# Expert attention: one two-bank region for a head's value products, two shared banks for the other jobs

### What does this kernel compute?

```python
def _gate(x, Wsel):
    s = jax.nn.sigmoid(jnp.einsum('bsd,hed->bhse', x, Wsel))
    _, idx = jax.lax.top_k(s, K)
    mask = jax.nn.one_hot(idx, E, dtype=s.dtype).sum(-2)
    return s * mask

def _moe_attn(x, Wq, Wk, Wv, Wo, Wsel_v, Wsel_o):
    q = _rope(jnp.einsum('bsd,hdp->bhsp', x, Wq))
    k = _rope(jnp.einsum('bsd,hdp->bhsp', x, Wk))
    gv = _gate(x, Wsel_v)
    v = jnp.einsum('bsd,bhse,hedp->bhsp', x, gv, Wv)
    att = jax.nn.softmax(jnp.einsum('bhsp,bhtp->bhst', q, k) / np.sqrt(P), axis=-1)
    o = jnp.einsum('bhst,bhtp->bhsp', att, v)
    go = _gate(x, Wsel_o)
    return jnp.einsum('bhsp,bhse,hepd->bsd', o, go, Wo)
```

### What does the change do?

The four shared banks become two, and the other two banks become one region of 1024 floats for the values of one head, both halves of the tokens. One gating instruction reads that region. The second head's values move behind the extra jobs of the step. The banks that the other jobs take now alternate between two.

```diff
-        shared = [bank(f"shared{n}") for n in range(4)]
+        shared = [bank(f"shared{n}") for n in range(2)]
+        value_ps = ctx.enter_context(nc.psum_tensor("b_values", [P, ST * E * DH], F32))
...
-            values_of = [("v", g + 1, k, st) for k in range(2) for st in range(ST)] if g + 1 < STEPS else []
-            turned = [("qkT", g + 2, 0, 0)] if g + 2 < STEPS else []
-            order += values_of[0:2] + turned + values_of[2:4] + extra_jobs(g)
+            order += ([("qkT", g + 2, 0, 0)] if g + 2 < STEPS else []) + extra_jobs(g)
...
-            eng.wait_ge(jobs_free[number[name] % 4], number[name] // 4 + 1)
-            return number[name] % 4
+            eng.wait_ge(jobs_free[number[name] % 2], number[name] // 2 + 1)
+            return number[name] % 2
...
-                wait_read(pool, "v", g, k, 1)
+                pool.wait_ge(value_read, 2 * g + k + 1)
...
-                b = wait_done(dve, "v", g, k, st)
+                dve.wait_ge(value_done, 2 * g + k + 1)
                 gv = gate[:, i % 2, 0].rearrange("p (t h e) -> p t h e", t=ST, e=E)
-                nc.vector.tensor_tensor(mixed[:, k, st], shared[b][:].rearrange("p (e d) -> p e d", e=E),
-                                        gv[:, st, h, :].unsqueeze(2).broadcast_to([P, E, DH]), ALU.mult)\
-                    .then_inc(jobs_free[b], 1)
+                nc.vector.tensor_tensor(mixed[:, k], value_ps[:].rearrange("p (t e d) -> p t e d", t=ST, e=E),
+                                        gv[:, :, h, :].unsqueeze(3).broadcast_to([P, ST, E, DH]), ALU.mult)\
+                    .then_inc(value_read, 1)
...
                 if ahead:
                     row_max(g + 1)
-                    mix(g + 1, 0, 0)
+                    mix(g + 1, 0)
                 between(g, 0)
-                if ahead:
-                    mix(g + 1, 0, 1)
                 if g + 2 < STEPS:
                     job_low(qk_parts(g + 2), "qkT", g + 2, 0, 0)
-                if ahead:
-                    mix(g + 1, 1, 0)
                 between(g, 1)
                 if ahead:
-                    mix(g + 1, 1, 1)
+                    mix(g + 1, 1)
                 between(g, 2)
...
-            def values(g, k, st):
+            def values(g, k):
                 i, h = g // PAIRS, 2 * (g % PAIRS) + k
-                token_rows(i, st, lambda a, c: w_cols[:, a, h, c, OV:OQ], "v", g, k, st)
+                if g > 0 or k > 0:
+                    pe.wait_ge(value_read, 2 * g + k)
+                for st in range(ST):
+                    mm = token_rows(i, st, lambda a, c: w_cols[:, a, h, c, OV:OQ],
+                                    value_ps[:, st * E * DH:(st + 1) * E * DH])
+                mm.then_inc(value_done, 1)
...
                 if g + 1 < STEPS:
                     scores(g + 1)
-                    values(g + 1, 0, 0)
-                    values(g + 1, 0, 1)
+                    values(g + 1, 0)
                 if g + 2 < STEPS:
                     turn_qk(g + 2)
-                if g + 1 < STEPS:
-                    values(g + 1, 1, 0)
-                    values(g + 1, 1, 1)
                 for name in extra_jobs(g):
                     extra(*name)
+                if g + 1 < STEPS:
+                    values(g + 1, 1)
                 weigh_values(g)
```

More of the change, by code:

```diff
@@ L766, in phase_expert_attention @@
         order += [("sel", 0, 0, 0), ("qkT", 0, 0, 0), ("qkT", 1, 0, 0)]
-        order += [("p", 0, 2, 0), ("p", 0, 2, 1), ("p", 0, 3, 0)] + [("v", 0, k, st) for k in range(2) for st in range(ST)]
+        order += [("p", 0, 2, 0), ("p", 0, 2, 1), ("p", 0, 3, 0)]
         for g in range(STEPS):
-            values_of = [("v", g + 1, k, st) for k in range(2) for st in range(ST)] if g + 1 < STEPS else []
-            turned = [("qkT", g + 2, 0, 0)] if g + 2 < STEPS else []
-            order += values_of[0:2] + turned + values_of[2:4] + extra_jobs(g)
+            order += ([("qkT", g + 2, 0, 0)] if g + 2 < STEPS else []) + extra_jobs(g)
         number = {name: n for n, name in enumerate(order)}
         split_number = {name: n for n, name in enumerate(x for x in order if x[0] in ("xT", "qkT"))}
-        jobs_done = [sem(f"jobs_done{n}") for n in range(4)]
-        jobs_free = [sem(f"jobs_free{n}") for n in range(4)]
+        jobs_done = [sem(f"jobs_done{n}") for n in range(2)]
+        jobs_free = [sem(f"jobs_free{n}") for n in range(2)]
+        value_done, value_read = sem("value_done"), sem("value_read")
         def wait_free(eng, *name):
-            eng.wait_ge(jobs_free[number[name] % 4], number[name] // 4 + 1)
-            return number[name] % 4
+            eng.wait_ge(jobs_free[number[name] % 2], number[name] // 2 + 1)
+            return number[name] % 2
         def wait_done(eng, *name):
-            eng.wait_ge(jobs_done[number[name] % 4], number[name] // 4 + 1)
-            return number[name] % 4
+            eng.wait_ge(jobs_done[number[name] % 2], number[name] // 2 + 1)
+            return number[name] % 2
         def wait_read(eng, *name):
-            eng.wait_ge(jobs_free[number[name] % 4], number[name] // 4 + 2)
+            eng.wait_ge(jobs_free[number[name] % 2], number[name] // 2 + 2)
         def x_parts(par):
@@ L1019, in scale_gates, with mix @@
                     .then_inc(gates_scaled, 1)
-            def mix(g, k, st):
+            def mix(g, k):
                 i, h = g // PAIRS, 2 * (g % PAIRS) + k
[L1024 to L1028, removed]
-                b = wait_done(dve, "v", g, k, st)
+                if h == 0:
+                    dve.wait_ge(dve_chain, gate_link[(0, 1) if i > 0 else (0,)])
+                if g > 0:
+                    dve.wait_ge(mixed_read, 2 * g + k - 1)
+                dve.wait_ge(value_done, 2 * g + k + 1)
                 gv = gate[:, i % 2, 0].rearrange("p (t h e) -> p t h e", t=ST, e=E)
-                nc.vector.tensor_tensor(mixed[:, k, st], shared[b][:].rearrange("p (e d) -> p e d", e=E),
-                                        gv[:, st, h, :].unsqueeze(2).broadcast_to([P, E, DH]), ALU.mult)\
-                    .then_inc(jobs_free[b], 1)
+                nc.vector.tensor_tensor(mixed[:, k], value_ps[:].rearrange("p (t e d) -> p t e d", t=ST, e=E),
+                                        gv[:, :, h, :].unsqueeze(3).broadcast_to([P, ST, E, DH]), ALU.mult)\
+                    .then_inc(value_read, 1)
             def row_max(g):
@@ L1043, in job_low @@
                 dve.wait_ge(jobs_high, split_number[name] + 1)
-                b = number[name] % 4
+                b = number[name] % 2
                 low_part(nc, dst[LO], shared[b][:], dst[HI]).then_inc(jobs_free[b], 1)
@@ L1069, in _ @@
             for k in range(2):
-                for st in range(ST):
-                    mix(0, k, st)
+                mix(0, k)
             moments_of(1)
@@ L1127, in _ @@
         def _(act):
-            for n in range(4):
+            for n in range(2):
                 act.sem_inc(jobs_free[n], 1)
@@ L1240, in turn_x, with token_rows @@
                 mm.then_inc(jobs_done[b], 1)
-            def token_rows(i, st, wt, *name):
-                b = wait_free(pe, *name)
+            def token_rows(i, st, wt, out):
                 for c in range(DC):
-                    mm = product(nc, shared[b][:], lambda k: srcT[:, i % 2, k, c, st * P:(st + 1) * P],
+                    mm = product(nc, out, lambda k: srcT[:, i % 2, k, c, st * P:(st + 1) * P],
                                  lambda k: wt(k, c), c == 0, c == DC - 1)
-                mm.then_inc(jobs_done[b], 1)
+                return mm
             def project_qk(i, unit, st):
@@ L1254, in project_qk @@
                     wait_read(pe, "xT", i, 0, 0)
-                token_rows(i, st, lambda k, c: w_cols[:, k, lo:lo + 4, c, OQ:OS], "p", i, unit, st)
-            def values(g, k, st):
+                b = wait_free(pe, "p", i, unit, st)
+                token_rows(i, st, lambda k, c: w_cols[:, k, lo:lo + 4, c, OQ:OS], shared[b][:]).then_inc(jobs_done[b], 1)
+            def values(g, k):
                 i, h = g // PAIRS, 2 * (g % PAIRS) + k
-                token_rows(i, st, lambda a, c: w_cols[:, a, h, c, OV:OQ], "v", g, k, st)
+                if g > 0 or k > 0:
[4 more added lines that the diff above has]
+                mm.then_inc(value_done, 1)
             def gate_logits(i):
@@ L1348, in _ @@
             for k in range(2):
-                for st in range(ST):
-                    values(0, k, st)
+                values(0, k)
             for g in range(STEPS):
```

### What does the profiler show before the change?

One profiled execution on the slowest core, in us unless ns is written; L12 is line 12 of the kernel. 1 busy time (PEld: TensorE's weight loads), 2 busy tenths in 40 slices (PEclk: granted clock), 3 DMA queues, 4 the chain that ended last, 5 costly groups with the idle time before them and its releaser, 6 DMA issues. The chain is left out here.

```text
span 3039.3 us, 59817 instructions
## 1 busy us (share of the span) xinstructions
PE 2845.2 (94%) x23360; PEld 1975.3 (65%) x23360; DVE 2449.3 (81%) x4170; ACT 1569.4 (52%) x3741; POOL 1245.5 (41%) x1411
## 2 busy tenths in 40 slices
PE   6999999997899999999999999997799999999997
PEld 4777777775455555555555555554688888888886
DVE  6888888886788888888888888885687888888875
ACT  6777777776344444444444444443244343443433
POOL 2443444343355555555555555554022221222222
PEclk9999999999899999999999999998899999999999
DMA  3111111111000011011011000003988787887881
GB/s 105 38 49 52 40 49 47 50 38 38 25 25 29 30 34 34 25 34 34 31 34 34 31 28 26 27 27 90 257 186 198 173 200 180 190 196 173 201 188 46
DMA packets 94871, 250.20 MB, mean 82 GB/s; under 512 B 10240, under 2 KB 55936, under 8 KB 78208
## 3 DMA queue, kind: packets, MB, share of 16 engines
q1 hardware_dynamic: 94592, 246.39, 32.0%
HBM read 210.70 MB, written 35.65 MB: 81 GB/s over the span
## 5 line engine op out<-in xcount | busy, mean ns | idle before, releaser
L130 PE MATMUL b_shared<-expert_weights,b_srcT 128*128 128x512 f16 (+1 forms) x4032 | 904.9, 376 | 51.8 <-DVE b_mixed L1031 38.4
L130 PEld LDWEIGHTS b_shared<-expert_weights,b_srcT 128*128 128x128 f16 x4032 | 379.1, 98 | 498.1 <-DVE b_mixed L1031 64.4
L130 PE MATMUL c_acc<-output_weights,expert_weights 128*128 128x256 f16 x4096 | 683.4, 274 | 0.0
L130 PE MATMUL c_acc<-c_output_low,expert_weights 128*128 128x256 f16 x2048 | 561.6, 274 | 21.5 <-DVE expert_weights L1594 21.5
L1690 ACT CAST expert_weights<-c_gated 128x1024 f16<-128x1024 f32 x256 | 259.1, 1012 | 538.7 <-DVE c_gated L1587 317.9
L872 POOL TENSOR_TENSOR b_partial<-b_mixed 128x512 f32<-128x512 f32 x256 | 369.3, 1443 | 246.6 <-DVE b_mixed L1031 231.7
L328 POOL TENSOR_SCALAR a_probs<-a_probs,a_inv_sum 128x256 f32<-128x256 f32 x512 | 258.1, 522 | 437.6 <-DVE a_inv_sum L380 437.6
L130 PEld LDWEIGHTS c_acc<-output_weights,expert_weights 128*128 128x128 f16 x4096 | 403.1, 98 | 50.4 <-issue 0.3
L1170 ACT ACTIVATE b_probs<-b_pair,b_neg_max 128x256 f32<-128x256 f32 x512 | 238.7, 474 | 378.0 <-DVE b_neg_max L1038 378.0
L1594 DVE TENSOR_TENSOR expert_weights<-c_gated,expert_weights 128x1024 f16<-128x1024 f32 x256 | 312.2, 1220 | 101.8 <-ACT expert_weights L1690 97.3
L1587 DVE TENSOR_TENSOR c_gated<-expert_weights,c_headsT 128x1024 f32<-128x1024 f32 x256 | 323.0, 1262 | 58.0 <-DMA expert_weights<-gateT_scratch 42.5
(11 more groups left out here) (135 smaller groups left out, 4776.1 us busy)
## 6 DMA issues: line engine op xcount, KB each, us to landing
expert_weights<-gateT_scratch SPq DMA_DIRECT2D x256, 512.0 KB, 11.6
headsT_scratch<-b_headsT SPq DMA_DIRECT2D x64, 256.0 KB, 2.4
c_headsT<-headsT_scratch SPq DMA_DIRECT2D x32, 512.0 KB, 11.5
a_raw_next<-in_b_weights SPq DMA_DIRECT2D x16, 656.0 KB, 4.1
b_raw_next<-in_c_wo SPq DMA_DIRECT2D x16, 512.0 KB, 4.2
a_x_in<-in_x SPq DMA_DIRECT2D x16, 256.0 KB, 4.4
a_ctx_raw<-in_ctxT SPq DMA_DIRECT2D x16, 256.0 KB, 4.6
a_mask<-in_mask SPq DMA_DIRECT2D x16, 256.0 KB, 2.7
```

Of the source, the lines that this page charges most:

```text
L130: mm = nc.tensor.matmul(out, lhs(a), rhs(b), start=(first and n == 0), stop=(last and n == len(PASSES) - 1))
```

### How fast was the old version?

| | |
|---|---|
| time, median of 3 | 3043.28 us |
| profiled execution | 3041.05 us, span 3039.3 us |
| TensorE matmul busy | 2845.2 us (94%) |
| VectorE busy | 2449.3 us (81%) |
| ScalarE busy | 1569.4 us (52%) |
| GpSimd busy | 1245.5 us (41%) |
| mean granted TensorE clock | 0.984 |
| TensorE matmul groups, idle before products into the shared banks | 51.8 us, of it 38.4 us ended by gating on VectorE |

### What did the forecast say?

TensorE sets the pace in the expert attention (576.73 us busy of 600), without slack. Stalls of 2.0, 0.5, 1.8 and 2.2 us make 6.5 a sequence, about 15 x 6.5 = 98 us: forecast 3138 us, range 3105 to 3162.

### Did it help?

Change in run time: +5.5%.

The changed kernel takes 3208.57 us (median of 4 runs, 3203.88 to 3217.07) against 3043.33 us for the kernel before (4 runs). The ratio is 1.0551, 95% interval 1.0533 to 1.0570: slower by 165 us, where 95 us had been forecast.

The account below looks back on a forecast made before the run.

Parts of the forecast that it names:

- the sharing: Expert attention: with two banks, a step's third job takes the bank of that step's transposed queries and keys, and waits.
- Fused gating saves almost nothing: VectorE, expert attention: one 1024-element gating about 1220 ns against two of 681 ns, at most 0.14 us a step, off the path.
- The region costs little: Expert attention: the single value region costs little; first gating ends about 1.2 us after the row maximum.
- the last sequence: End of the expert attention: it has fewer jobs, so the total was taken as about 15 x 6.5 us.
- The wait in the first step: First step of a sequence: transpose of x would begin at 1464.4, its bank comes free at 1466.4; stall 2.0 us.
- The second and third steps: Second step: the 0.79 us wait for transposed x grows by about 0.5 us; third step: a bank stall of 1.8 us.
- The last step: Last step of a sequence: gate transposes wait for their bank until about 1539.2; with 2.7 us of value products, 2.2 us.
- The sum: All steps of a sequence: 6.5 us added, about 15 x 6.5 = 98 us over the kernel.
- The other side: Expert attention: if subtraction comes early enough, stalls vanish, kernel near 3015 us; chance 0.04 of over 0.2% faster.
- the removed waits on gating: Expert attention: products no longer wait on gating, about 38 us in the page's groups, including 1.59 us in the last step.

### Why the direction was right and the size too small

**The main cause.** The kernel became 165 us slower, because a step's third job takes the same PSUM bank as that step's transposed queries and keys, and now stands so close behind them that TensorE waits until VectorE has subtracted their low part. The forecast put the sharing down to the two banks, but the third job had that bank before as well: with four banks in turn it was the fourth request behind, as two requests for the second head's values came between, and their 2.65 us of products covered the subtraction. The change gave the values a region of their own and moved them behind the third job, while two banks in turn kept it on the same one. The waits for this bank total 141.9 us in the profile after the change, where the third jobs of the kernel before waited 2.5 us for that subtraction, and the clock that falls during them makes the same matmuls busy for 38.0 us more. With only those third jobs moved behind the second head's value products, the two banks and the fused gating untouched, the kernel took 3082.23 us instead of 3208.57, and no such wait was left. Nor was one left with these products ahead of all jobs, as before the change, on the same two banks. So two banks cost this only in the new order; the new order on four shared banks was not run. The Trainium skill, page "PSUM — Partial Sum Buffer", section "Specifications (TRN2)", lists 8 banks of 512 floats per partition. The kernel allocates exactly that, 2 + 2 + 4 after the change, so by this figure no third shared bank was to be had beside the value region; no run here tried one.

**Fused gating saves almost nothing: held.** One gating of 1024 elements takes 1220 ns against two of 681 ns. The forecast put this at 0.14 us of VectorE a step; it is 0.14 us for each head, so 0.28 us a step, as a step gates two heads. Nothing of it reached the time: VectorE's busy time rose from 2449.3 to 2479.8 us, since other instructions of it, pieces of the rotation above all, took longer than before; why was not tested. With the gatings and the region split again, and the jobs still on two banks, the kernel took 3192.75 us: region and fusing together cost 16 us rather than saving any.

**The region costs little: held in the sequences with projections, missed in the last one.** In the seventh step TensorE waits 0.43 us for gating after the change, 0.45 us before. In the last sequence, from its second step on, no projection stands between the two heads' products. There most steps wait 0.95 us and take 9.41 us instead of 8.28, and that sequence grew by 7.8 us. The prediction had counted it as free because it has fewer jobs; that is the very reason why it isn't. With the second head's products directly behind the transposes in every step TensorE waited 147.5 us for gating and the kernel took 3159.64 us, 116 us above the kernel before. So the region costs some 100 us when nothing covers it.

**The wait in the first step: right place, 2.0 us forecast, 2.50 us measured.** The forecast read the release of the bank off the timeline before the change, where the last gating of a sequence was one of 512 elements. Now it is one of 1024. The timeline of VectorE at the border of two sequences, before the change:

```profile
1540.47 0.68 DVE L1031 TENSOR_TENSOR b_mixed<-b_shared,b_gate 128x512 f32<-128x512 f32 x1
1541.07 0.68 DVE L1003 TENSOR_TENSOR b_rot<-b_qk,b_cos 128x512 f32<-128x512 f32 x1
...
1543.35 1.21 DVE L149 SCALAR_TENSOR_TENSOR b_probsT<-b_pair,b_probsT 128x1024 f16<-128x1024 f32 x1
```

After:

```profile
1453.92 1.23 DVE L1030 TENSOR_TENSOR b_mixed<-b_values,b_gate 128x1024 f32<-128x1024 f32 x1 [3.73 <-PE b_values L130]
1455.07 0.68 DVE L1003 TENSOR_TENSOR b_rot<-b_qk,b_cos 128x512 f32<-128x512 f32 x1
1455.78 1.64 DVE L1007 TENSOR_TENSOR b_qk<-b_rot 128x512 f32<-128x512 f32 x1
1457.35 1.21 DVE L149 SCALAR_TENSOR_TENSOR b_probsT<-b_pair,b_probsT 128x1024 f16<-128x1024 f32 x1
...
1462.46 0.69 DVE L149 SCALAR_TENSOR_TENSOR b_qkT<-b_shared,b_qkT 128x512 f16<-128x512 f32 x1 [1.65 <-ACT b_qkT L1130]
```

In both, VectorE has a gating and two pieces of rotation before the low part of the probabilities, and the gating starts at nearly the same point, 0.51 us ahead of the new step's first transpose (1540.98) before and 0.60 us ahead of it (1454.52) after. But the next instruction follows 0.60 us later before and 1.15 us after: the one gating waits for the products of both halves, though VectorE has been idle for 3.73 us. So the low part of the probabilities starts 2.83 us after the first transpose (1457.35 - 1454.52), where it was 2.37 us (1543.35 - 1540.98). The row maximum, the exponentials and the release follow 0.46 us later, about what the wait has over its forecast. With a gating for each half again this wait was 1.90 us.

**The second and third steps: near.** Forecast were 0.5 us more in the second step and 1.8 us in the third. The steps grew by 0.83 us (10.55 to 11.38) and 1.95 us (10.89 to 12.84).

**The last step: 2.2 us forecast, 3.6 to 5.1 us measured. This is the step of the prediction that failed.** The bank came free near where it was expected: the gates start 10.86 us into the step, forecast as 10.6. What was mis-sized is the price of the value products behind the wait, taken as 2.7 us from rows at full clock; they took 3.96 to 5.33 us in the 15 sequences. With the wait filled by work, at full clock, the step grew by 2.19 us (12.37 to 14.56), the very 2.2 us of the forecast. The same happened in 6 of 14 first steps, where these products took 3.79 to 4.44 us instead of 2.75. Over the kernel the same 23,360 matmuls were busy for 38.0 us more. With the waits filled by repeated projections, 450 more matmuls, the kernel took 3169.64 us, 38.9 us less. The Trainium skill, page "TensorE: Matmul & The Clock Gate", section "HAM oscillation — how this bites in real kernels", describes a kernel that falls back to the lower clock in each of its waits and pays again after every one; the trace agrees for the waits of 4.58 us, with a granted clock of 0.52 in the 2.6 us behind the 4.58 us wait and 1.00 after that.

**The sum.** 6.5 us a sequence was forecast, against 9.2 us where only the last step meets the lower clock (82.79 to 91.98), and more in the sequences whose first step meets it too. Over the 14 middle sequences that is 142.0 us measured against 91. With the waits filled a sequence took 90.40 us, 7.6 more than before, so 51 us of miss part into about 35 for the lower clock and about 16 for waits that were sized too small (0.7 us in the first step, 0.3 in the second, 0.15 in the third). The start of the phase, where no row had been read, adds 4.5 us ahead of the first step, and the first sequence grew by 10.6 us instead of 6.5. With the 7.8 us of the last sequence the misses are 51 + 4.5 + 4.1 + 7.8 = 67 us: the 97.5 us of the forecast's sum become 165. The largest single term that was left out is the clock, 38 us over the kernel.

**The other side.** The forecast said that if the subtraction released the bank in time, the removed waits on gating would leave a kernel of about 3015 us. Its own figures, 3043 less 38 us, make that 3005. The subtraction never came in time: the waits stand in all 15 sequences that have these jobs. And where the order of the jobs made them vanish, the kernel was still not faster, 3082.23 us, because the waits on gating were not gone. They were 41.5 us before, 17.0 after the change, in which other waits came ahead of them, and 54.5 us with the third jobs moved.

### What carries over to other kernels?

When buffers that are handed out in turn become fewer or their jobs change places, go through the order step by step, before and after, and ask for each request which job held that buffer last, when its reader lets go, and how much work stands between; two requests in one step behind a slow reader are a wait in every round, however idle the engines look on average. If the banks can't be had back, move work that needs another buffer between the two: here 2.65 us of value products in front of the third job gave back 126 of 165 us. Price a new wait on TensorE together with the matmuls behind it, and look in the trace at what they took behind a long wait. The kernel before already had one of 7.65 us, and the twelve value matmuls behind it took 4.13 us instead of 2.76:

```profile
800.20 4.13 PE L130 MATMUL b_shared<-expert_weights,b_srcT 128*128 128x512 f16 x12 [7.65 <-DVE b_mixed L1031]
```

### What did the runs show of the hardware that was not expected?

- More work, less time: 450 more matmuls in the place of waits took the kernel from 3208.57 to 3169.64 us, and the mean granted clock from 0.971 to 0.985.
- After a wait of 4.58 us the clock was low in all 15 last steps (15.97 to 17.44 us a step, against 14.56 with the wait filled). After one of about 2.50 us it was low in only 6 of 14 first steps. With the third jobs moved, a wait of 2.15 us was followed by it in 3 of 15 last steps; with a gating for each half, one of 1.90 us in none of 14 first steps. The timeline of one of the six, which takes 4.20 us for the twelve value matmuls:

```profile
902.54 0.91 PE L1232 MATMUL b_shared<-ident,b_src 128*128 128x128 f32 x4 [2.50 <-DVE b_qkT L149]
903.24 4.20 PE L130 MATMUL b_values<-expert_weights,b_srcT 128*128 128x512 f16 x12
```

The same wait costs 1.5 to 1.7 us more or nothing more, in the same program; what decides it was not tested.
